# Silu from the hyperbolic tangent for the first two units of the second pass, x loaded in four parts, and new orders on all engines

### What is the reference?

```python
H, G, HD, D, I = 16, 4, 8, 128, 352          # heads, key groups, head width, model width, hidden width

def fp4_quant_dequant(x):                    # blocks of 16 along the last axis
    scale = max(max(abs(block)) / 6.0, 1e-12)
    return nearest_of([0, .5, 1, 1.5, 2, 3, 4, 6], abs(block / scale)) * sign(block) * scale

def ffn(x, w_gate, w_up, w_down):            # every operand goes through fp4_quant_dequant first
    h = silu(fp4(x) @ fp4(w_gate).T) * (fp4(x) @ fp4(w_up).T)
    return fp4(h) @ fp4(w_down).T

def attention(x, w_qkv, w_o):
    q, k, v = split(x @ w_qkv)
    q, k = rope(q / (norm(q) + 1e-10)), rope(k / (norm(k) + 1e-10))
    return softmax(causal(q @ k.T / sqrt(HD))) @ v @ w_o

x = x + 0.5 * ffn(layernorm(x), ...)         # first pass; x: (8, 512, 128), float32
x = x + attention(layernorm(x), ...)
x = x + 0.5 * ffn(layernorm(x), ...)         # second pass, same weights
```

### What was edited?

Silu of units 4 and 5 is made from the hyperbolic tangent: ScalarE writes `th = tanh(g / 2)` (`gate_tanh`), VectorE makes `sg = (th + 1) * g` (`gated`), which is twice silu. Since `sg` is doubled there, `hidden` multiplies the other units by 2, the hidden activations and their smallest scale are doubled everywhere, and the scale put on the transposed down weights goes from 0.5 to 0.25. The ScalarE load of the silu table moves from ahead of `silu(4)` to behind `magnify(qx, 6)`. The load of x tiles 1 to 3 becomes three loads with a semaphore each. The order lists of all four engines and all tables of banks are new; some operations change engine (the letters in the Signal lines: V VectorE, G GpSimd, A ScalarE). Among them: `divide_blocks(qh, 4)`, `dequantise(qh, 2)`, `dequantise(qh, 8)`, `rotate(3)` and `low_k(3)` go to GpSimd, `evac_out(0)` to ScalarE, `rotate(0)` and `evac_x1(1)` to VectorE. The diff, cut: the other tables of banks, the rest of the VectorE and TensorE lists and some letters are left out.

```diff
-    W_BANK = (5, 5, 6)
...
+    W_BANK = (4, 0, 0)
...
+        th = sb("th", NT * FF)
...
-        l_x0, l_xrest, l_rope, l_wqkv, l_wo, l_gate, l_up, l_down, stored = (sem(n) for n in (
-            "x0_loaded", "xrest_loaded", "rope_loaded", "wqkv_loaded", "wo_loaded", "wgate_loaded", "wup_loaded",
+        l_rope, l_wqkv, l_wo, l_gate, l_up, l_down, stored = (sem(n) for n in (
+            "rope_loaded", "wqkv_loaded", "wo_loaded", "wgate_loaded", "wup_loaded",
             "wdown_loaded", "stored"))
+        l_x = [sem(f"x{t}_loaded") for t in range(NT)]
         w_padded, zeroed, ident_made, half_made, eps_made, hide_made, ident16_made, h_padded, v_ones, c_made = (sem(n) for n in (
...
-        s_xdeq = Signal("x_quantised", "GGGGVGGG")
...
+        s_xdeq = Signal("x_quantised", "GGGGGVGG")
...
-        s_hdeq = Signal("h_quantised", "GVVVGGGGVV")
+        s_hdeq = Signal("h_quantised", "GVGVGGGGGV")
...
-        s_silu = Signal("silu_ready", "A" * 10)
+        s_silu = Signal("silu_ready", "AAAAVVAAAA")
+        s_th = Signal("tanh_ready", "----AA")
...
-        s_rot = Signal("rotated", "GGVV")
+        s_rot = Signal("rotated", "VGVG")
...
-                   lambda p: hq[:, start_of(p, FP):start_of(p, FP) + PIECES[p][2]], smallest=SCALE_MIN)
+                   lambda p: hq[:, start_of(p, FP):start_of(p, FP) + PIECES[p][2]], smallest=2 * SCALE_MIN)
...
-            xv, xd = x_in.rearrange("(t p) d -> p t d", p=P), x[:, :].rearrange("p (t d) -> p t d", d=D)
...
-            sp.dma_start(xd[:, 1:NT, :], xv[:, 1:NT, :]).then_inc(l_xrest, 16)
+            for t in range(1, NT):
+                sp.dma_start(cols(x, t, D), x_in[t * P:(t + 1) * P, :]).then_inc(l_x[t], 16)
...
+            def low_k(t):
+                pool.wait_ge(*s_khi.done(t))
+                pool.tensor_tensor(k_parts(t)[:, :, :, 1, :], twice(span(kn, t, G * HD)),
+                                  k_parts(t)[:, :, :, 0, :].bitcast(F32), ALU.subtract).then_inc(s_klo.of(t), 1)
...
-            identity(); attention_constants(); divide_blocks(qw, 0); root_x(0); back_x(0); divide_blocks(qw, 1)
-            dequantise(qx, 0); dequantise(qw, 0); root_x(1); dequantise(qw, 1); root_x(2); back_x(1); back_x(2)
-            root_x(3); dequantise(qx, 1); dequantise(qx, 2); divide_blocks(qw, 2); back_x(3); dequantise(qx, 3)
-            divide_blocks(qh, 0); dequantise(qw, 2); dequantise(qh, 0); divide_blocks(qh, 1); divide_blocks(qh, 2)
-            divide_blocks(qh, 3); root_a(0); rope_cos(0); rope_sin(0); rotate(0); root_a(1); rope_sin(1)
-            rope_cos(1); rotate(1); root_a(2); rope_cos(2); rope_sin(2); root_a(3); rope_sin(3); hide_later(2)
-            hide_later(3); rope_cos(3); hide_later(4); hide_later(5); root_x(4); hide_later(6); root_x(5)
-            hide_later(7); back_x(4); dequantise(qx, 5); root_x(6); back_x(6); dequantise(qx, 6); dequantise(qh, 4)
-            divide_blocks(qh, 5); root_x(7); back_x(7); dequantise(qx, 7); dequantise(qh, 5); dequantise(qh, 6)
-            divide_blocks(qh, 7); divide_blocks(qh, 9); dequantise(qh, 7)
+            identity(); attention_constants(); divide_blocks(qw, 0); root_x(0); divide_blocks(qw, 1); back_x(0)
+            dequantise(qx, 0); dequantise(qw, 0); dequantise(qw, 1); root_x(1); root_x(2); back_x(1); back_x(2)
+            dequantise(qx, 1); dequantise(qx, 2); divide_blocks(qw, 2); root_x(3); back_x(3); divide_blocks(qh, 0)
+            dequantise(qx, 3); dequantise(qw, 2); dequantise(qh, 0); divide_blocks(qh, 1); divide_blocks(qh, 2)
+            divide_blocks(qh, 3); rope_cos(0); rope_sin(0); dequantise(qh, 2); root_a(0); rope_sin(1); rope_cos(1)
+            root_a(1); rotate(1); root_a(2); rope_cos(2); rope_sin(2); root_a(3); rope_sin(3); hide_later(2)
+            hide_later(3); rope_cos(3); rotate(3); hide_later(4); low_k(3); hide_later(5); root_x(4); back_x(4)
+            hide_later(6); root_x(5); hide_later(7); dequantise(qx, 4); root_x(6); back_x(6); dequantise(qx, 6)
+            divide_blocks(qh, 4); dequantise(qh, 4); divide_blocks(qh, 5); root_x(7); back_x(7); dequantise(qx, 7)
+            dequantise(qh, 5); dequantise(qh, 6); divide_blocks(qh, 7); divide_blocks(qh, 9); dequantise(qh, 7)
+            dequantise(qh, 8)
...
-                               scale=0.5 if n == 2 else 1.0).then_inc(s_wTe.of(n), 1)
+                               scale=0.25 if n == 2 else 1.0).then_inc(s_wTe.of(n), 1)
...
+            def gate_tanh(p):
+                act.wait_ge(*s_gate.done(p))
+                act.activation(piece(th, p), bank(G_BANK[p], PIECES[p][2]), ACT.Tanh, scale=0.5).then_inc(s_th.of(p), 1)
...
-            load_weights(); load_table(0, ACT.Silu); evac_x0(0); square_x(0); magnify(qw, 0); magnify(qx, 0)
-            evac_x0(1); evac_x0(2); evac_x0(3); magnify(qw, 1); square_x(1); square_x(2); wo_mean(); evac_x(0)
-            evac_w(0); square_x(3); magnify(qx, 1); magnify(qx, 2); evac_w(1); silu(0); magnify(qx, 3); evac_x(1)
-            evac_x(2); magnify(qw, 2); silu(1); evac_x(3); magnify(qh, 0); silu(2); silu(3); load_table(1, ACT.Exp)
-            evac_w(2); evac_wqkv(); evac_h(0); magnify(qh, 1); evac_x1(0); magnify(qh, 2); square_qk(0); square_a(0)
-            evac_h(1); evac_qk(0); magnify(qh, 3); evac_x1(1); evac_h(2); square_qk(1); square_a(1); evac_qk(1)
-            evac_x1(2); evac_h(3); high_q(0); high_k(0); square_qk(2); evac_v(1); square_a(2); evac_x1(3)
-            evac_qk(2); evac_q(0); evac_k(0); square_qk(3); evac_qk(3); high_k(1); centre_wo(); evac_v(2)
-            square_a(3); exp(0); exp(1); exp(2); exp(3); exp(4); exp(5); exp(6); exp(7); exp(8); exp(9); exp(10)
-            exp(11); evac_o(1); square_x(4); exp(12); square_x(5); exp(13); magnify(qx, 4); magnify(qx, 5); exp(14)
-            exp(15); exp(16); exp(17); exp(18); exp(19); load_table(2, ACT.Silu); silu(4); square_x(6); evac_x(5)
-            magnify(qx, 6); evac_pv(6); magnify(qh, 4); silu(5); evac_o(3); evac_x(6); square_x(7); silu(6)
-            magnify(qx, 7); evac_h(4); magnify(qh, 5); evac_x(7); magnify(qh, 6); silu(7); silu(8); silu(9)
-            evac_h(5); magnify(qh, 7); evac_h(6); magnify(qh, 8); magnify(qh, 9); evac_out(1); evac_out(2)
+            load_weights(); evac_x0(0); load_table(0, ACT.Silu); square_x(0); magnify(qw, 0); magnify(qx, 0)
+            evac_x0(1); evac_x0(2); evac_x0(3); magnify(qw, 1); square_x(1); evac_x(0); square_x(2); evac_w(0)
+            magnify(qx, 1); magnify(qx, 2); evac_w(1); square_x(3); silu(0); wo_mean(); magnify(qx, 3); evac_x(1)
+            evac_x(2); magnify(qw, 2); silu(1); magnify(qh, 0); silu(2); evac_x(3); silu(3); evac_w(2); evac_h(0)
+            magnify(qh, 1); evac_wqkv(); evac_x1(0); centre_wo(); magnify(qh, 2); evac_qk(0); square_qk(0)
+            magnify(qh, 3); evac_h(1); square_a(0); load_table(1, ACT.Exp); evac_h(2); evac_qk(1); square_qk(1)
+            square_a(1); evac_h(3); evac_x1(2); high_q(0); high_k(0); evac_v(0); evac_x1(3); evac_v(1); square_qk(2)
+            square_a(2); evac_q(0); evac_qk(2); square_qk(3); evac_qk(3); high_q(1); high_k(1); square_a(3); exp(0)
+            evac_k(1); exp(1); exp(2); exp(3); exp(4); exp(5); exp(6); exp(7); exp(8); exp(9); exp(10); exp(11)
+            evac_o(1); square_x(4); exp(12); magnify(qx, 4); square_x(5); exp(13); magnify(qx, 5); exp(14); exp(15)
+            exp(16); exp(17); exp(18); exp(19); evac_x(5); gate_tanh(4); square_x(6); gate_tanh(5); magnify(qx, 6)
+            load_table(2, ACT.Silu); evac_pv(6); evac_x(6); magnify(qh, 4); evac_o(3); silu(6); square_x(7)
+            magnify(qx, 7); magnify(qh, 5); evac_h(4); evac_x(7); magnify(qh, 6); evac_out(0); silu(7); silu(8)
+            silu(9); evac_h(5); magnify(qh, 7); magnify(qh, 8); evac_h(6); magnify(qh, 9); evac_out(1); evac_out(2)
             evac_h(8); evac_h(9)
...
             def hidden(p):
                 dve.wait_ge(*s_silu.done(p))
                 dve.wait_ge(*s_up.done(p))
-                dve.tensor_tensor(piece(h, p), piece(sg, p), bank(U_BANK[p], PIECES[p][2]),
-                                  ALU.mult).then_inc(s_hid.of(p), 1)
+                dve.scalar_tensor_tensor(out=piece(h, p), in0=piece(sg, p), scalar=2.0 if s_silu.homes[p] == "A" else 1.0,
+                                         in1=bank(U_BANK[p], PIECES[p][2]), op0=ALU.mult,
+                                         op1=ALU.mult).then_inc(s_hid.of(p), 1)
+
+            def gated(p):
+
+                dve.wait_ge(*s_th.done(p))
+                dve.scalar_tensor_tensor(out=piece(sg, p), in0=piece(th, p), scalar=1.0, in1=bank(G_BANK[p], PIECES[p][2]),
+                                         op0=ALU.add, op1=ALU.mult).then_inc(s_silu.of(p), 1)
 
             def eps_a(t):
...
-            round_sum(qx, 4); round_sum(qx, 5); code(qx, 4); code(qx, 5); back_x(5); dequantise(qx, 4); evac_pv(4)
-            evac_x(4); denominators(2); divide_o(2); evac_o(2); block_max(qx, 6); block_scale(qx, 6)
```

(106 more changed lines are left out.)

72 lines of the change are left out of this document (22 added, 50 removed).

### What did one profiled run look like?

The page is one execution under the profiler, slowest core; times in us unless marked ns, Lnnn a source line. Parts: engine busy times, 40 slices in busy tenths (PEclk is TensorE's granted clock), DMA queues, the critical chain, the costliest instruction groups (busy, mean ns, idle before and its releaser), DMA issues.

```text
span 72.6 us, 1412 instructions; the slowest of 8 cores (72.0 to 72.6 us)
## 1 busy us (share of the span) xinstructions
PE 63.4 (87%) x393; PEld 40.1 (55%) x393; DVE 58.4 (80%) x227; ACT 52.7 (73%) x132; POOL 38.0 (52%) x81
## 2 busy tenths in 40 slices
PE   0989976799988999999779989999999999899970
PEld 0969754355664886462442276233372565788960
DVE  0157999899999999999998998576318999999920
ACT  2514679769966678999959996999998647366620
POOL 5607899864874869660954701791002127647300
PEclk9999999999999999999999999999999999999999
DMA  0795000000000000000000000000000000010021
GB/s 0 208 194 158 10 0 0 0 0 9 0 14 0 0 0 0 0 0 0 0 0 0 0 5 9 0 0 0 0 0 0 0 9 0 0 36 0 0 72 36
DMA packets 2503, 1.38 MB, mean 19 GB/s; under 512 B 320, under 2 KB 2496, under 8 KB 2496
## 3 DMA queue, kind: packets, MB, share of 16 engines
q1 hardware_dynamic: 2352, 1.23, 7.1%
q10 hardware_dynamic: 144, 0.07, 0.3%
HBM read 1.03 MB, written 0.26 MB: 18 GB/s over the span
## 4 chain that ended last, share of the span: by engine, by line
DVE 38%; PE 28%; issue 10%; ACT 9%; POOL 6%; DMA 5%; DVEq 0%; POOLq 0%; ACTq 0%
ACT probs L524 5%; DMA x<-x_in 5%; DVE h L635 4%; DVE psum L565 4%; PE psum L809 4%; PE psum L909 3%; DVE ht L591 3%; PE psum L967 3%; DVE ht L586 3%; PE psum L929 2%; POOL hq L338 2%; PE psum L955 2%; ACT L414 2%; DVE hq L597 2%; PE psum L839 2%
## 5 line engine op out<-in xcount | busy, mean ns | idle before, releaser
L524 ACT ACTIVATE probs<-psum 128x1024 f32<-128x1024 f32 x20 | 19.0, 1032 | 1.1 <-PE psum L955 1.0
L967 PE MATMUL psum<-probs,v_sb 128*32 128x512 f32 x80 | 10.2, 602 | 0.1
L809 PE MATMUL psum<-ident 128*128 128x128 f32 x38 | 8.3, 359 | 1.9 <-POOL ident L318 1.9
L345 POOL TENSOR_TENSOR rstd<-vareps,half 128x1 f32<-128x1 f32 x8 | 4.4, 550 | 10.5 <-ACT square L475 10.5
L392 POOL TENSOR_SCALAR_AFFINE_SELECT probs<-probs 128x1024 f32<-128x1024 f32 x6 | 6.8, 1144 | 4.0 <-ACT probs L524 4.0
L809 PEld LDWEIGHTS psum<-ident 128*128 128x128 f32 x38 | 7.3, 268 | 2.0 <-POOL ident L318 1.9
L863 PE MATMUL psum<-wT,xT 128*128 128x352 f32 (+2 forms) x20 | 6.5, 423 | 0.5 <-ACT xT L427 0.4
L955 PE MATMUL psum<-qT,kT 32*128 32x512 f32 x40 | 5.9, 490 | 0.5 <-DVE kT L602 0.2
L872 PE MATMUL psum<-wT,xT 128*128 128x352 f32 (+2 forms) x20 | 6.3, 412 | 0.1
L955 PEld LDWEIGHTS psum<-qT,kT 32*128 32x128 f32 x40 | 2.8, 181 | 5.9 <-ACT probs L524 2.5
L338 POOL TENSOR_TENSOR hq<-ht,hscale 128x352 f32<-128x352 f32 (+1 forms) x5 | 3.6, 711 | 4.0 <-DVE ht L591 4.0
(11 more groups left out here) (134 smaller groups left out, 161.7 us busy)
## 6 DMA issues: line engine op xcount, KB each, us to landing
out<-x_out SPq DMA_DIRECT2D x4, 64.0 KB, 1.6
wraw<-in_L_ffn_w_gate SPq DMA_DIRECT2D x1, 192.0 KB, 3.5
wraw<-in_L_ffn_w_up SPq DMA_DIRECT2D x1, 192.0 KB, 3.3
x<-x_in SPq DMA_DIRECT2D x1, 192.0 KB, 4.1
wraw<-in_L_ffn_w_down SPq DMA_DIRECT2D x1, 176.0 KB, 5.0
wqkv_sb<-in_L_attn_w_qkv SPq DMA_DIRECT2D x1, 96.0 KB, 4.8
x<-x_in ACTq DMA_DIRECT2D x1, 64.0 KB, 3.3
wo_sb<-in_L_attn_w_o SPq DMA_DIRECT2D x1, 64.0 KB, 4.2
```

Of the source, the lines that this page charges most:

```text
L524: act.activation(probs[:, at:at + PAIR * J * P], psum[:, first:first + PAIR * 512], ACT.Exp, scale=ATT_SCALE).then_inc(s_exp.of(n), 1)
L809: pe.matmul(bank(place, P), ident[:, :], ident[:, :], start=True, stop=True)
L967: ins = pe.matmul(bank(PV_BANK[t])[g * ROWS:(g + 1) * ROWS, :], cols(v_sb, kt * G + g, ROWS), group_probs(m, g), start=m == FIRST_STEP[t], ...
```

### How fast was the old version?

| what | value |
|---|---|
| median of 3 runs | 74.69 us (74.16, 74.69, 75.22) |
| profiled execution, its own time | 74.32 us |
| its span, slowest core (range of the 8) | 72.6 us (72.0 to 72.6) |
| TensorE matmul busy | 63.4 us (87%), 393 instructions |
| VectorE busy | 58.4 us (80%), 227 instructions |
| ScalarE busy | 52.7 us (73%), 132 instructions |
| GpSimd busy | 38.0 us (52%), 81 instructions |
| chain that ended last | VectorE 38%, TensorE 28%, issue 10%, ScalarE 9%, GpSimd 6%, DMA 5% |

### What did the forecast say?

It took VectorE to bound the stages before and after the exponentials and ScalarE the exponentials; 74.7 - 0.7 (end) - 0.3 (middle) - 0.2 (first stage) gave about 73.5 us, range 72.5 to 74.9.

### What happened to the run time?

The kernel now needs 2.8% less time.

The changed kernel takes 72.46 us (median of 4 runs, 72.36 to 72.63) against 74.45 us for the kernel before on the same chip (median of 4, 74.16 to 75.22). The ratio is 0.9716, 95% interval 0.9669 to 0.9763: faster by 2.0 us. Two later sets of runs of the kernel before gave medians of 74.73 us (8 runs) and 74.72 us (13 runs), so the gain may be up to 2.3 us. The profiled execution took 72.52 us. The ratios leave out executions in which one core at a lower granted clock held back the whole: two of four of the kernel before with two operations moved, and one of 13 of the kernel before.

The account below looks back on a forecast made before the run.

Parts of the forecast that it names:

- 0.7 us off the stage behind the exponentials: After the last exponential: without the table load ahead of unit 4's silu, VectorE's idle stretch is filled; 0.7 us off.
- 0.3 off the exponentials: Middle stage: a subtraction stretched under GpSimd masking moves to GpSimd; ScalarE has only 1.1 us of waits; 0.3 us off.
- 0.2 off the stage ahead of them: Up to the first exponential, VectorE nearly always busy: similar stretched operations lie in its chain; 0.2 us off.
- an idle stretch of VectorE: Where exponentials give way to the last stage: VectorE stood idle 1.41 us before 54.56, to be filled using the tangent.
- might delay it by half a microsecond: Last stage: the moved silu table load stands ahead of unit 7's attention output copy, which may come half a microsecond later.
- 0.6 us sooner: Last stage: tangent starts near 53.7, ends near 54.2, VectorE adds one operation; h of unit 4 some 0.6 us sooner.
- this subtraction move to GpSimd: Exponentials: the 128x64 subtraction, 1.11 us during GpSimd masking against 0.22 us at another time, moves to GpSimd.
- ScalarE's waits were thought to be 1.1 us in all: Exponentials: ScalarE's 20 exponentials are 19.0 us busy and wait 1.1 us in all, so only 0.3 us was taken.
- The term for the lists: First stage: 0.2 us off, because stretched operations lie in VectorE's chain there as in the middle.
- three x loads bring next to nothing: Start of the first stage: the x transposes waited on a bank rather than on the data, so next to nothing gained.
- The danger that the prediction named: Projections: exp table load holds back copies feeding VectorE's chain by 1.28 us, extra VectorE work eats end gain; 75.5 us.

### Why was the prediction wrong: the two stages ahead were undersized, and the end lost instead of gaining?

The prediction was 73.5 us (72.5 to 74.9); the time is 72.46 us, just outside. The direction was right. It took 0.7 us off the stage behind the exponentials, 0.3 off the exponentials and 0.2 off the stage ahead of them. The median core measured +0.2, -1.1 and -0.6 us, and the slowest core gained a further 0.4 us, for which there was no term. That the sum still came within 1.1 us of the time is partly luck: the end was wrong to one side and the rest to the other.

**Main cause of the measured 2.0 us.** ScalarE's stage of exponentials became 1.13 us shorter (22.05 to 20.92 us from the first to the end of the last exponential). Of this, 0.42 to 0.65 us are measured for taking the last tile's rotate, which had sat out a GpSimd mask, and `low_k` off VectorE; the rest goes with the third tile's subtraction, which no longer sits out a mask, and with the new lists. The first stage became 0.61 us shorter on the median core: 0.3 to 0.56 us by three loads for x tiles 1 to 3 in place of one, the rest by the lists behind the copies of x. The slowest core gained some 0.4 us more, since the cores now lie closer together. The tangent with its lists did not shorten the end of the kernel: from the last exponential to the last output copy it takes 17.10 us, 16.91 before.

**The end: 0.7 us was forecast, 0.2 us was lost.** The prediction said that taking the silu table load off the way to unit 4's hidden values fills an idle stretch of VectorE, which it took as the limit of this stage, and it gave no cost to the new lists. It said that the load, now ahead of the copy of unit 7's attention output, might delay it by half a microsecond, and left that out of the sum. What failed is that step: in the changed kernel the chain that sets this stage runs through TensorE for 4.3 us behind the last exponential. TensorE's list puts unit 5's gate products ahead of the last attention products, which end only at 54.96 us, 3.52 us after the last exponential instead of 2.95, and the copy begins 3.59 us after it instead of 3.02. The load ends at about the same time (54.86 us) and would by itself hold the copy nearly as long. But the products alone do it too: with silu taken from its table again inside the new lists, and the load away from there, the copy began at 3.60 us just the same.

The gain for unit 4 was missed too: `h` began 1.78 us after the last exponential instead of 1.90, not 0.6 us sooner, since VectorE first had the maximum, scale and inverse of x unit 6 to do, the maximum waited for TensorE until 0.48 us after the exponential, and `gated` and the division of x unit 6 stood between. Yet within the new lists the tangent is worth about what was forecast: with silu from its table the last stage took 17.78 us instead of 17.10 and the kernel 0.8 us more. So without the tangent the new lists are 0.87 us slower here than the old ones (17.78 against 16.91), and the tangent gives back 0.68 of it. In the old lists it costs instead. With it put for unit 4 into the otherwise unchanged kernel before, the last stage grew by 0.52 us; the kernel was slower, ratio 1.0071 (1.0033 to 1.0109). There the copy began 0.52 us later, behind the load, and VectorE's division of unit 4's hidden values 0.47 us later, behind the extra operation; no run tells which of the two sets the loss.

**The exponentials: 0.3 us was forecast, 1.13 us came.** The mechanism was seen in part (one subtraction of 1.11 us instead of 0.22 under a mask). But the prediction had this subtraction move to GpSimd, and it stays on VectorE: what moved is the last tile's. The size was cut because ScalarE's waits were thought to be 1.1 us in all, and only a part of them was taken to go. Two things were wrong in that. The 1.1 us are only the waits right ahead of an exponential; the timeline has 0.26 and 0.34 us more, ahead of the copy and the square that stand between exponentials 11 and 12. And most of it went: the wait ahead of exponential 6 fell from 0.79 to 0.27 us, and the two others vanished, 1.12 us together. What the rotate and `low_k` on VectorE cost was measured from both sides. With only the last tile's rotate and low_k moved from VectorE to GpSimd in the kernel before, the stage shrank from 22.05 to 21.40 us (ratio of the kernel 0.9891, 0.9833 to 0.9949). With only these two put back on VectorE in the changed kernel it grew from 20.92 to 21.34 us (0.9777 against 0.9716), and the rotate took 1.00 us again, from 0.26 us after the start of a mask to just behind its end. The moves also take 0.5 us of plain work off VectorE; no run separates this from the 0.7 us of waiting, which is the larger part by the rows. The remaining 0.5 to 0.7 us go with the third tile's subtraction, which now comes 0.15 us before the mask instead of under it, and with the new lists around it; no run separated these two either.

The Trainium skill has this in "SBUF — State Buffer", section "Who interferes with whom": a VectorE instruction with two SBUF inputs contends with a GpSimd instruction that reads SBUF, and whichever issues first keeps the shared pair for its whole instruction. The rows agree: of the two masks back to back, the rotate waited out the one that was running and finished at 39.06 us, long before the second one's end at 40.02. The copy of 128x512 from PSUM takes 0.68 to 0.69 us both under masks and without.

**The first stage: 0.2 us was forecast, for the lists; 0.61 us came, about half of it or more from the loads.** The term for the lists was about right: with the whole head as before in the changed kernel (one load, the wait on tile 0's division, the old start of VectorE's list), the copies of x tiles 1 to 3 began when they did in the kernel before (7.59 against 7.58 us), and the first exponential still 0.31 us sooner (30.56 against 30.87). Whether stretched operations are its reason, as the prediction had it, was not tested. What failed is the other step, that three x loads bring next to nothing because their transposes waited on a bank rather than on the data. With only one load in place of three in the changed kernel, the first exponential began at 30.82 us instead of 30.26 (medians of the cores) and the kernel took 73.40 us instead of 72.46; by the ratios, which compare each with the kernel before on its own chip, it was 0.65 us slower. With the wait and the old start of VectorE's list restored besides, the kernel was no slower (73.28 us). The mistake was one of reading: the page and the timeline show the slowest core, and on that core the single load landed 4.1 us after its issue at 1.81 us, well before the bank came free. On other cores of the same execution it took up to 5.4 us and landed at 7.2 us, 0.2 us after tile 0's division was done. There the data was as late as the bank. What three loads bring with the wait kept was not measured.

The danger that the prediction named, the exp table load amid the projections, did not show in the time: the load runs there (22.99 to 24.27 us on one core), and the first exponential came 0.61 us sooner all the same.

Why one load of 192 KB lands later than three of 64 KB on the same queue stays open. The Trainium skill, "DMA: Bandwidth & Descriptors", section "Rules for kernel authors", advises to gather small transfers into large ones and says that under 64 KB mostly overhead is paid. Loads of exactly 64 KB paid here: on one core all three had landed by 6.7 us, where the single one landed at 7.2 us on the same core of the kernel before.

### What carries over to other kernels?

Size a stage by all waits of its limiting engine, also those ahead of the small operations between the large ones, and look at other cores than the slowest before you say that a load is early enough. When a cost is moved rather than removed, find what stands behind its new place and give it a term in the sum, and ask for each new order which engine the chain of the stage then runs through. In this kernel a VectorE operation with two SBUF inputs that began under a GpSimd mask took the rest of the mask as its own time (1.00 us instead of 0.3); moving it with one more operation to GpSimd, between two masks, shortened the stage by 0.4 to 0.65 us.

### What did the runs show of the hardware that was not expected?

- Three loads of 64 KB, issued 0.5 us apart, each landed within 3.9 us of their issue on one core, where on the same core the one load of 192 KB issued at the place of the first took 5.4 us in the kernel before and 5.6 us in the changed kernel with one load.
- Tangent and exponential need no table load between them: in the changed kernel the last exponential ends at 51.44 us and the tangent runs at 51.70 us with only a copy between. The Trainium skill has both in one set ("ScalarE: Activation LUTs", section "Table sets: the hidden batching unit"). The load of the silu table takes 1.28 us, and the next operation starts at once behind it (54.74 us in the kernel before, after a load from 53.45 us).
- The changed kernel has four table loads, the kernel before three: since a copy now stands ahead of the first silu, a load is made for it at 1.27 us and another for silu at 4.76 us. Tile 0's division still came earlier than before on most cores (6.59 against 6.80 us), so it cost nothing that could be seen.
